# A long-convolution block in fp32 on one core: stores, networks and opening reordered, last results stored from ScalarE's queue

## The chip, the cores and the metric

One core of one Trainium2 chip. The metric is the device time of one execution in microseconds (us). Engines are named as the profile names them: PE is TensorE's matmuls, PEld its weight loads, DVE is VectorE, ACT is ScalarE, POOL is GpSimd, SP is SyncE, which here does nothing but issue DMAs.

## The reference

Input x is (8, 64, 64, 96): 8 images of 64 rows and 64 columns with 96 channels. D1 is 288.

```python
xn = srms(x)                              # x / (rms over the 96 channels + 1e-8)
u = silu(xn @ u_w.T + u_b)                # 96 -> 288
v = silu(xn @ v_w.T + v_b)                # 96 -> 288
# per channel, a causal+anticausal Toeplitz product along H and one along W:
out = tno(v, H-axis, rpe2...) + tno(v, W-axis, rpe1...)
out = (u * out) @ o_w.T + o_b + x         # 288 -> 96, plus the shortcut
```

`tno` is written in the reference with FFTs of length 128. Its coefficients come from `rpe_net`, a network with three layers of 256 that turns each of 128 relative positions into 288 coefficients: `h = relu(srms(h)) @ lw.T + lb`, three times, and then an output layer. There are two such networks, one for each axis.

## The kernel before, in words

Images go in two halves of 4. A half has 32 steps; a step t is one pair of rows of the 4 images, 4 x 128 tokens. Engines run separate instruction lists and meet at semaphores; the order on each engine is the order of the code. Five stretches follow one another on PE:

- **Phase A** (half 0, steps 0 to 31 in 8 chunks of CH = 4). For each step POOL scales x by the norms (`scale_a0`), PE transposes it (`transpose_x`, one step ahead), ACT copies the high part to `xh` (`high_x`), DVE makes the low part `xl` (`low_x`), PE projects in four pairs of banks (`project`, pairs 0 and 1 for v, 2 and 3 for u), and ACT applies silu. v stays in SBUF; u goes by `store_u` to DRAM, alternately from `u_out` and from place 2 of `u_in`. Norms of a chunk: POOL squares (`square_a0`), DVE sums (`sum_a0`) and runs 14 small pieces (`norms_a0`, `run`). The two networks ride along in the first four chunks: `rpe_sums`, `rpe_spreads`, `rpe_layers`, `rpe_result` on PE, `rpe_norm`, `rpe_finish`, `rpe_out` on DVE. Before the first step PE runs 12 + 34 + 8 idle transposes (`warm`).
- **Phase C, half 0**: 36 units of 8 channels. A unit is `along_columns`, the next unit's `transpose_v`, and `along_rows`. Its Toeplitz matrices are copied by DVE (`toeplitz`) from one of three stage buffers, filled by SP (`load_stage`) from the coefficients in DRAM. The stage buffers lie on the places of `u_in` named in `STAGE_PLACES`, `toepB[1]` lies on `u_out`. Results go back over v (ACT `evacuate_y`, and for the last unit two DVE copies that count `conv_crossed`). The norms of half 1 are computed on the side, a chunk every four units (`load_norms`, `sum_a1`, `norms_a1`).
- **body0**: for each step, gate (POOL multiplies u, reloaded into `u_in`, by the convolved v), transposition of the gated tile, output projection and `add_x` of half 0, mixed with the projections of half 1.
- **Phase C, half 1**, as for half 0.
- **body1**: gate, transposition, output projection and addition of half 1, 32 steps. u is reloaded three steps ahead into four places, x for the addition (`load_xe`) into four places `x_e1`, from which the result is stored.

All DMAs are issued by SP, one after another in the order of its list; an SP wait holds everything behind it. In body1 SP's list for step t is:

```python
sp.wait_ge(y_transposed, NCH * STEPS + NCH * t)
load_u(1, t + 3, r + 3)
if not first or r >= 2:
    store_out(1, t - 2, r + 2)      # waits for o_ready: add_x of step t - 2
if not first:
    sp.wait_ge(o_stored[1][r], 16 * c)
    load_xe(1, t, r)
```

The start of the gate of a half (`open_b`) does the first 256 channels of step 0 as soon as their units are convolved, the other 32 when the last unit is.

Of the kernel before, what the change touches and what calls it, by code (L numbers as in the profile page):

```python
# [33 lines left out]
D = 288  # L34
# [9 lines left out]
NCH = 3  # L44
# [14 lines left out]
def tno_kernel(nc, x, x_eT, u_wT, u_b, v_wT, v_b, o_wT, o_b, pos_w, pos_b, lwT, lb, out_wT, out_b, out):  # L59
# [7 lines left out]
    with ctx:  # L67
# [65 lines left out]
        STAGE_PLACES = ((0, 1, 3), (0, 1, 2))  # L133
# [84 lines left out]
        FIRST = 2  # L218
        WARM = (12, 34, 8)
# [31 lines left out]

        block = ctx.enter_context(nc.Block())

        @block.sync
        def _(sp):
# [5 lines left out]
            def tokens_of(array, half, step):  # L261

                j, first = step // (STEPS // 2), STEPS * half + 2 * (step % (STEPS // 2))
                return array[first:first + 2].rearrange("s e (j m) -> j e s m", j=2)[j]

# [5 lines left out]
            sp.dma_start(r_pw[:, 0], pos_w).then_inc(pos_loaded, 16)  # L271
            sp.dma_start(r_pw[:, 1], pos_b).then_inc(pos_loaded, 16)
# [58 lines left out]
            def store_out(half, t, r):  # L331
                k = r % (2, CH)[half]
                sp.wait_ge(o_ready, STEPS * half + t + 1)
                sp.dma_start(tokens_of(out, half, t), (x_e, x_e1)[half][:, k].rearrange("e (s m) -> e s m", s=2)
                             ).then_inc(o_stored[half][k], 16)

# [12 lines left out]
            def phase_a(c, first, last):  # L349
                if c + 3 < CHUNKS:  # L350
                    load_x_all(c + 3)
                for r in range(CH):
                    if last and r == 1:
                        sp.wait_ge(a_stored, 32 * A_PARTS)
                        for n in range(STAGES):
                            load_stage(0, n)
                    store_u(0, CH * c + r, u_tile(0, r), ua_stored[r % 2])
                    part = CH * (c - LAYERS - 1) + r
                    if 0 <= part < A_PARTS:
                        store_a(part)  # L360
# [29 lines left out]
            def phase_b0():  # L390
# [3 lines left out]
                def body(c, first, last):  # L394
                    for r in range(CH):
# [10 lines left out]
                        if not (first and r == 0):  # L406
                            store_out(0, t - 1, r + 1)
# [8 lines left out]
                store_out(0, STEPS - 1, STEPS - 1)  # L416

            def phase_b1():
                def body(c, first, last):
                    for r in range(CH):  # L420
# [4 lines left out]
                        if not first or r >= 2:  # L425
                            store_out(1, t - 2, r + 2)
# [5 lines left out]
                for t in range(STEPS - 2, STEPS):  # L432
                    store_out(1, t, t)
# [12 lines left out]
        def _(pool):  # L446
# [111 lines left out]
            def body1(c, first, last):  # L558
                for r in range(CH):
                    if not (last and r == CH - 1):  # L560
# [5 lines left out]
        def _(act):  # L566
            def high_x(xs, r, bank=X_BANK):
# [114 lines left out]
            chunks(act, body1)  # L682
# [3 lines left out]
        def _(dve):  # L686
# [128 lines left out]
            dve.wait_ge(x_all_loaded, 32)  # L815
# [426 lines left out]
```

## Time and profile before

| | |
|---|---|
| median of 3 runs | 775.45 us (774.66 to 776.88) |
| the profiled execution | 774.17 us, span 772.4 us |
| PE busy | 744.4 us (96%) |
| ACT busy | 532.1 us (69%) |
| DVE busy | 479.1 us (62%) |
| POOL busy | 280.9 us (36%) |
| DMA, mean | 209 GB/s, 161.15 MB |

The span is the time from the first to the last instruction of the program on the core. PE is busy almost throughout, so what matters is the time in which PE waits and the time in which its granted clock is at the lower level. "Idle before" in a row of a timeline is the wait of that engine ahead of the row, with what ended it.

### The profile page before, as it was taken

How to read it: one execution, taken by the hardware profiler on the slowest of the kernel's cores; microseconds unless marked ns; L12 is line 12 of the kernel's file. 1: busy time of each engine (PE TensorE's matmuls, PEld its weight loads, DVE VectorE, ACT ScalarE, POOL GpSimd, SP SyncE). 2: the span in 40 equal slices, each digit the busy share in tenths (PEclk: the TensorE clock that was granted, in tenths of full speed). 3: DMA queues.
4: the chain of work that ended last, by engine and by line, in shares of the span. 5: the costliest groups of instructions: out<-in, count | busy, mean ns of one | idle time of the engine just before them, and what ended most of it. 6: DMA issues, size and time to landing. Idle time of an engine off the chain costs nothing.

```text
span 772.4 us, 19174 instructions
## 1 busy us (share of the span) xinstructions
PE 744.4 (96%) x7202; PEld 679.2 (88%) x7202; DVE 479.1 (62%) x860; ACT 532.1 (69%) x864; POOL 280.9 (36%) x187
## 2 busy tenths in 40 slices
PE   8999999989999998899999999998999999899998
PEld 7899899988999998799999999988999999777886
DVE  7876655248889887444444444445554455488887
ACT  3566688756676665777777777774666666566775
POOL 4333442112122114555555554420000000488985
PEclk9999999999999999999999999999999999999999
DMA  8755576698988785588888988868555556589996
GB/s 195 207 159 168 166 188 188 195 218 182 205 200 181 168 179 154 158 276 270 264 272 268 271 271 269 267 164 214 133 137 137 130 129 152 173 249 313 344 331 201
DMA packets 132308, 161.15 MB, mean 209 GB/s; under 512 B 69772, under 2 KB 97420, under 8 KB 132236
## 3 DMA queue, kind: packets, MB, share of 16 engines
q1 hardware_dynamic: 132236, 160.15, 74.5%
q8 instruction: 50, 0.82, 0.5%
q14 instruction: 22, 0.18, 0.1%
HBM read 109.49 MB, written 50.63 MB: 207 GB/s over the span
## 4 chain that ended last, share of the span: by engine, by line
PE 86%; DVE 5%; DMA 4%; ACT 1%; issue 1%; POOL 1%; SPq 1%; POOLq 0%; ACTq 0%; DVEq 0%
PE ps L1035 23%; PE ps L1137 16%; PE ps L1058 11%; PE ps L1109 10%; PE ps L1048 10%; PE ps L1122 9%; PE ps L1024 3%; PE ps L1061 2%; DMA stage<-a_dram 1%; PE ps L1067 1%; DMA u_dram<-u_out 1%; DMA u_in<-u_dram 1%; DMA u_dram<-u_in 1%; POOL u_in L530 1%; DVE r_diag L735 1%
## 5 line engine op out<-in xcount | busy, mean ns | idle before, releaser
L530 POOL TENSOR_TENSOR u_in<-u_in,v 128x1152 f32<-128x1152 f32 (+2 forms) x66 | 174.7, 2653 | 153.0 <-DMA u_in<-u_dram 138.9
L934 DVE TENSOR_TENSOR g<-ps,g 128x512 fp32r<-128x512 f32 (+1 forms) x192 | 125.5, 680 | 49.4 <-ACT g L598 42.8
L883 DVE COPY toepB<-stage 64x512 f32<-64x512 f32 x144 | 102.5, 712 | 83.2 <-PE ps L1137 70.9
L1137 PE MATMUL ps<-toepB,vt 128*128 128x128 f32 x1152 | 141.4, 276 | 0.9 <-DVE toepB L883 0.9
L1137 PEld LDWEIGHTS ps<-toepB,vt 128*128 128x128 f32 x1152 | 135.9, 194 | 1.2 <-issue 1.2
L1035 PE MATMUL ps<-wv,xh 97*128 97x288 f32 x512 | 118.1, 306 | 4.2 <-DVE xl L790 4.2
L1035 PE MATMUL ps<-wu,xh 97*128 97x288 f32 x512 | 121.1, 302 | 0.0
L790 DVE TENSOR_TENSOR xl<-ps,xh 96x512 fp32r<-96x512 f32 x64 | 43.7, 683 | 117.3 <-ACT xh L570 117.3
L574 ACT ACTIVATE v<-ps 128x576 f32<-128x576 f32 (+1 forms) x128 | 83.5, 653 | 37.2 <-PE ps L1035 28.7
L1048 PE MATMUL ps<-ident,u_in 128*128 128x128 f32 (+1 forms) x768 | 100.9, 274 | 4.7 <-POOL u_in L530 3.5
L1058 PE MATMUL ps<-g,wo 128*96 128x512 f32 x384 | 102.7, 403 | 0.0
L626 ACT COPY vt<-ps 128x1024 f32<-128x1024 f32 x72 | 72.9, 1013 | 37.9 <-PE ps L1109 37.9
L1048 PEld LDWEIGHTS ps<-ident,u_in 128*128 128x128 f32 (+1 forms) x768 | 82.9, 127 | 14.5 <-issue 2.9
L1035 PEld LDWEIGHTS ps<-wu,xh 97*128 97x128 f32 x512 | 88.6, 191 | 2.8
L574 ACT ACTIVATE u_out<-ps 128x576 f32<-128x576 f32 x96 | 62.3, 652 | 41.8 <-PE ps L1035 35.0
L1035 PEld LDWEIGHTS ps<-wv,xh 97*128 97x128 f32 x512 | 85.8, 189 | 5.6 <-issue 3.4
L1122 PE MATMUL ps<-v,toepA 64*64 64x128 f32 x2304 | 83.0, 280 | 5.9 <-DVE toepA L877 3.6
L594 ACT CAST g<-ps 128x512 fp32r<-128x512 f32 x128 | 68.9, 590 | 27.5 <-PE ps L1048 27.5
L638 ACT COPY v<-ps 64x512 f32<-64x512 f32 x140 | 81.4, 582 | 3.4
L633 ACT COPY v<-ps 128x512 f32<-128x512 f32 x72 | 42.2, 587 | 58.4 <-PE ps L1137 58.4
L1122 PEld LDWEIGHTS ps<-v,toepA 64*64 64x64 f32 x2304 | 64.9, 132 | 14.7 <-issue 3.8
L1058 PEld LDWEIGHTS ps<-g,wo 128*96 128x96 f32 x384 | 60.0, 163 | 18.6
(83 smaller groups left out, 1053.3 us busy)
## 6 DMA issues: line engine op xcount, KB each, us to landing
stage<-a_dram SPq DMA_DIRECT2D x144, 256.0 KB, 4.3
u_in<-u_dram SPq DMA_DIRECT2D x64, 576.0 KB, 5.5
u_dram<-u_out SPq DMA_DIRECT2D x48, 576.0 KB, 3.3
x_e<-in_x_eT SPq DMA_DIRECT2D x64, 192.0 KB, 4.4
out<-x_e SPq DMA_DIRECT2D x64, 192.0 KB, 4.1
u_dram<-u_in SPq DMA_DIRECT2D x16, 576.0 KB, 3.3
x_n<-in_x SPq DMA_DIRECT2D x16, 384.0 KB, 5.6
xa<-in_x SPq DMA_DIRECT2D x64, 96.0 KB, 4.7
```

The lines of the kernel that those rows point to most:

```text
L530: return nc.gpsimd.tensor_tensor(out=tile, in0=tile, in1=v[:, start // 2:end // 2, bass.ds(t * NB, NB)].rearrange("p c n e -> p n c e"), o ...
L574: nc.scalar.activation(target, source, ACT.Silu).then_inc(silu_done, 1)
L626: nc.scalar.copy(vt[n % 2][:], ps[:, VT_BANK:VT_BANK + 2].rearrange("p b (c m) -> p (b c) m", m=P)).then_inc(vt_ready, 1)
L638: nc.scalar.copy(v[to, pair + pairs:pair + 2 * pairs], ps[of, bank + 1].rearrange("p (c e m) -> p c m e", e=2, m=P)).then_inc(conv_out, 1)
L883: nc.vector.tensor_copy(toepB[n % 2][rows, :, rows], stage[half][n % STAGES][rows, axis].rearrange("p k c -> p c k")[:, :, ::-1]).then_inc ...
L934: nc.vector.tensor_tensor(out=low, in0=ps[0:w, bank], in1=high.bitcast(f32), op=ALU.subtract).then_inc(gl_ready, 1)
L1035: last = nc.tensor.matmul(ps[:, bank + n % 2, 0:D], (xh, xl)[xp][r % 2][:, n * P:(n + 1) * P], w[:, wp], start=(k == 0), stop=(k == len(SP ...
L1048: last = nc.tensor.transpose(columns[:, n // 2, n % 2], u_in[:, r % CH, n, k * P:k * P + KW[k]], ident[:])
L1058: nc.tensor.matmul(ps[0:E, bank], wo[:, 2 * k + wp], tile[:, 2 * k + gp], start=(k + s == 0), stop=False)
L1109: last = nc.tensor.transpose(ps[:, VT_BANK + c // NB, (c % NB) * P:(c % NB + 1) * P], v[:, UNIT // 2 * n + c // 2, :, c % 2], (ident, swap ...
L1122: last = nc.tensor.matmul(ps[to, SET_BANK[n % 2] + b, c * P:(c + 1) * P], toepA[n % 2][of, ch], v[of, UNIT // 2 * n + ch // 2, :, ch % 2], ...
L1137: last = nc.tensor.matmul(ps[:, SET_BANK[n % 2] + c // NB, (c % NB) * P:(c % NB + 1) * P], vt[n % 2][:, c], toepB[n % 2][:, c], start=Fals ...
```

## The change

Part by part, in the order of the stretches:

1. **Opening.** The loads of `pos_w` and `pos_b` are issued by ACT instead of SP. DVE squares steps 2 and 3 only after POOL has scaled step 0. POOL scales steps 2 and 3 between the squares of chunk 1 instead of after them. On DVE the sum and the norms of chunk 1 come later: the sum after `low_x` of step 2, the 14 pieces after `rpe_norm(0)`.
2. **Networks.** On PE each network step comes after pair 1 of its step's projection instead of ahead of pair 0 (`networks`).
3. **End of phase A.** SP stores u of steps 29 and 30 ahead of the first stage loads that stood before them, and the third stage buffer is loaded after the store of step 30.
4. **Phase C, half 0.** The norms of half 1 start one unit later (`NORMS_FROM`); the reload of u into place 2 moves from unit 4 to unit 34; `low_x` of the first step of half 1 stands ahead of the last two DVE copies instead of behind them.
5. **Half 1.** The stage buffers lie on places 1, 2, 3 of `u_in`, so place 0 is loaded early instead of place 3; `open_b` gates the first 256 channels of steps 0 and 1 early.
6. **body1.** Results of half 1 are stored by ACT, at step t for step t - 3 (SP before: t - 2). ACT's loop over the chunks is written out.

```diff
-        STAGE_PLACES = ((0, 1, 3), (0, 1, 2))
+        STAGE_PLACES = ((0, 1, 3), (1, 2, 3))
...
+        NORMS_FROM = 4
...
+        def store_out(engine, half, t, r):
+            k = r % (2, CH)[half]
+            engine.wait_ge(o_ready, STEPS * half + t + 1)
+            engine.dma_start(tokens_of(out, half, t), (x_e, x_e1)[half][:, k].rearrange("e (s m) -> e s m", s=2)
+                             ).then_inc(o_stored[half][k], 16)
...
-            sp.dma_start(r_pw[:, 0], pos_w).then_inc(pos_loaded, 16)
-            sp.dma_start(r_pw[:, 1], pos_b).then_inc(pos_loaded, 16)
...
                 for r in range(CH):
+                    store_u(0, CH * c + r, u_tile(0, r), ua_stored[r % 2])
                     if last and r == 1:
                         sp.wait_ge(a_stored, 32 * A_PARTS)
-                        for n in range(STAGES):
+                        for n in range(2):
                             load_stage(0, n)
-                    store_u(0, CH * c + r, u_tile(0, r), ua_stored[r % 2])
+                    if last and r == 2:
+                        load_stage(0, 2)
...
                     load_stage(half, n)
-                    if half == 0 and n == STAGES + 1:
+                    if half == 0 and n == NORMS_FROM + 1:
                         for k in range(2):
                             sp.wait_ge(ua_stored[k], 16 * (STEPS // 2))
+                        load_norms(0)
+                    if half == 0 and n % 4 == 0 and n > NORMS_FROM:
+                        load_norms((n - NORMS_FROM) // 4)
+                    if half == 0 and n == UNITS - 2:
                         load_u(0, 2, 2)
-                        load_norms(0)
-                    if half == 0 and n % 4 == 3 and 0 < n // 4 < CHUNKS:
-                        load_norms(n // 4)
...
                     sp.wait_ge(ub_stored, 16 * STEPS)
-                    load_u(1, 3, 3)
+                    load_u(1, 0, 0)
...
                         if t == STEPS - 1:
                             sp.wait_ge(y_transposed, NCH * t)
-                            for n in range(STAGES):
+                            for n in range(2):
                                 load_stage(1, n)
+                            sp.wait_ge(y_transposed, NCH * (t + 1))
+                            load_stage(1, 2)
...
-                        if not first or r >= 2:
-                            store_out(1, t - 2, r + 2)
                         if not first:
                             sp.wait_ge(o_stored[1][r], 16 * c)
                             load_xe(1, t, r)
...
-                for t in range(STEPS - 2, STEPS):
-                    store_out(1, t, t)
...
-            for r in range(CH):
-                square_a0(1, r)
+            for r in range(FIRST, CH):
+                scale_a0(r, 0, r)
+                for k in range(2 * (r - FIRST), 2 * (r - FIRST) + 2):
+                    square_a0(1, k)
...
-                    if not (first and r < FIRST):
+                    if not first:
                         scale_a0(CH * c + r, c, r)
...
-                gate(half, 0, 0, 1, 0, EARLY).then_inc(ug_part, 1)
+                for t in range(1 + half):
+                    gate(half, t, t, 1, 0, EARLY).then_inc(ug_part, 1)
                 conv_through(pool, half, UNITS - 1)
-                pool.wait_ge(ug_part, half + 1)
-                gate(half, 0, 0, 1, EARLY, D).then_inc(ug_ready, 1)
+                for t in range(1 + half):
+                    pool.wait_ge(ug_part, half + t + 1)
+                    gate(half, t, t, 1, EARLY, D).then_inc(ug_ready, 1)
...
+            act.dma_start(r_pw[:, 0], pos_w).then_inc(pos_loaded, 16)
+            act.dma_start(r_pw[:, 1], pos_b).then_inc(pos_loaded, 16)
...
                     t = CH * c + r
+                    if not first or r == CH - 1:
+                        store_out(act, 1, t - 3, r + 1)
                     for k in range(NCH):
                         high_g(STEPS + t, k, NCH * (r % 2) + k, g1[r % 2], 0 if first and r < 2 else STEPS + t - 1)
...
-            chunks(act, body1)
+            for c in range(CHUNKS):
+                body1(c, c == 0, c == CHUNKS - 1)
+            for t in range(STEPS - 3, STEPS):
+                store_out(act, 1, t, t)
...
             dve.wait_ge(x_all_loaded, 32)
+            dve.wait_ge(x_scaled, 1)
             squares_of(FIRST, CH - FIRST)
...
-                    if first and r == 0:
+                    if first and r == 1:
                         sum_a0(1)
...
                     if networks and r == 2:
                         rpe_norm(c)
+                    if first and r == 2:
+                        run(pieces)
...
                 if half == 0:
                     set_x_rows(0)
+                    low_x(STEPS, 0)
                 dve.wait_ge(conv_done, UNITS * (half + 1))
...
-                if half == 0:
-                    low_x(STEPS, 0)
...
                         project(0, t, r, pair)
                         if opening and pair == 1:
                             transpose_x(t + 1, r + 1)
+                        if pair == 1:
+                            networks(c, r)
```

`networks(c, r)` calls the same four functions under the same conditions as the lines that it replaces; only the second `rpe_result` stays ahead of the projection.

## Rows read from the trace of the kernel before

**Rows 1.** The waits of PE: engine, line and releaser, us in total, times, longest.
```profile
PE ps L1035 <- DVE xl L790: 4.2, 3, 2.4
PE ps L992 <- DVE r_diag L735: 4.0, 3, 1.5
...
PE ps L1048 <- POOL u_in L530: 3.5, 3, 1.9
PE ps L1122 <- ACT u_out L574: 2.3, 1, 2.3
...
PE ps L1048 <- DVE g L934: 1.2, 1, 1.2
PE ps L1137 <- DVE toepB L883: 0.9, 1, 0.9
PE ps L1024 <- POOL xa L463: 0.8, 2, 0.6
```

**Rows 2.** Busy time by stretch: us, PE, PEld, DVE, ACT, POOL, PEclk, DMA share, GB/s.
```profile
22.00:25.00 3.00, 3.00 (x14) 2.97 (x15) 2.93 (x6) 1.68 (x3) 0.45 (x1) 0.50 0.89 158
159.00:161.00 2.00, 2.00 (x12) 2.00 (x11) 0.44 (x1) 0.65 (x1) 0.35 (x1) 0.50 0.97 235
303.00:307.00 4.00, 1.58 (x14) 1.42 (x13) 2.75 (x5) 0.59 (x1) 1.49 (x2) 1.00 0.59 160
673.50:676.50 3.00, 3.00 (x14) 2.58 (x15) 1.38 (x2) 1.67 (x3) 3.00 (x2) 0.56 0.36 141
705.44:764.37 58.93, 58.93 (x383) 47.49 (x381) 52.18 (x81) 42.24 (x80) 53.64 (x20) 1.00 1.00 321
```

**Rows 3.** Timeline of PE in the opening: start, us, instruction, idle before.
```profile
6.75 6.30 PE L1067 MATMUL ps<-ident 128*128 128x128 f32 x34
...
30.72 0.64 PE L1024 MATMUL ps<-ident,xa 128*96 128x128 f32 x4 [0.24 <-POOL xa L463]
```

**Rows 4.** Timeline of DVE in the opening.
```profile
14.81 2.20 DVE L718 TENSOR_SCALAR n_tmp<-n_tmp 128x8 f32<-128x8 f32 x1
...
17.83 0.17 DVE L699 TENSOR_SCALAR n_tmp<-n_tmp 128x10 int32<-128x10 int32 x1
...
20.70 0.20 DVE L720 RECIPROCAL rn<-n_tmp 128x8 f32<-128x8 f32 x1
...
22.01 1.74 DVE L741 TENSOR_REDUCE n_tmp<-x_sq 128x16 f32<-128x1536 f32 x1
```

**Rows 5.** Timeline of POOL in the opening.
```profile
14.59 3.18 POOL L476 TENSOR_TENSOR x_sq<-free_rows 128x384 f32<-128x384 f32 x4
```

**Rows 6.** SP's DMA issues at the end of phase A.
```profile
144.37 4.05 SPq L346 DMA_DIRECT2D stage<-a_dram  x6
...
157.40 0.32 SPq L323 DMA_DIRECT2D u_dram<-u_out  x1
```

**Rows 7.** The chain that ended last, at 148 and at 670 us: start, us, what.
```profile
148.47 7.69 DMA u_dram<-u_out
...
670.33 3.10 POOL u_in L530 x2
```

**Rows 8.** Timeline of DVE at both ends of phase C, half 0.
```profile
160.56 1.45 DVE L883 COPY toepB<-stage 64x512 f32<-64x512 f32 x2 [4.51 <-DMA u_dram<-u_out]
...
303.96 1.41 DVE L918 COPY v<-ps 64x512 f32<-64x512 f32 x2 [2.29 <-PE ps L1137]
```

**Rows 9.** Timeline of PE in unit 1 of phase C, half 0.
```profile
164.96 1.95 PE L1137 MATMUL ps<-toepB,vt 128*128 128x128 f32 x16
```

**Rows 10.** Timeline of POOL at the end of phase C, half 1.
```profile
660.31 2.42 POOL L530 TENSOR_TENSOR u_in<-u_in,v 128x1024 f32<-128x1024 f32 x1 [129.28 <-DMA u_in<-u_dram]
```

**Rows 11.** Line L318, the reloads of u in body1.
```profile
DMA to landing us min/median/max: 3.7/5.8/7.2
```

**Rows 12.** Line L334, the stores of results in body1.
```profile
DMA to landing us min/median/max: 2.1/4.0/5.8
```

**Rows 13.** Timeline of ACT in one step of body1.
```profile
717.69 1.08 ACT L594 CAST g<-ps 128x512 fp32r<-128x512 f32 x2 [0.81 <-PE ps L1048]
```

More of the change, by code:

```diff
@@ L250, in conv_through, with tokens_of @@
                 engine.wait_ge(conv_crossed, 2 * (half + 1))
+        def tokens_of(array, half, step):
+            j, first = step // (STEPS // 2), STEPS * half + 2 * (step % (STEPS // 2))
+            return array[first:first + 2].rearrange("s e (j m) -> j e s m", j=2)[j]
+        def store_out(engine, half, t, r):
[3 more added lines that the diff above has]
+                             ).then_inc(o_stored[half][k], 16)
         block = ctx.enter_context(nc.Block())
@@ L259, in rows_of @@
                 return x[first:first + 2 * steps].rearrange("s (q c) (j i e) -> j i c (s q) e", q=2, j=2, i=2)[j, i]
-            def tokens_of(array, half, step):
-                j, first = step // (STEPS // 2), STEPS * half + 2 * (step % (STEPS // 2))
-                return array[first:first + 2].rearrange("s e (j m) -> j e s m", j=2)[j]
             def load_x_all(c):
@@ L329, in load_xe @@
                              ).then_inc(xe_loaded[half][k], 16)
[L331 to L335, printed above, removed]
             def load_stage(half, n):
@@ L406, in body @@
                         if not (first and r == 0):
-                            store_out(0, t - 1, r + 1)
+                            store_out(sp, 0, t - 1, r + 1)
                         if t == STEPS - 1:
                             sp.wait_ge(y_transposed, NCH * t)
-                            for n in range(STAGES):
+                            for n in range(2):
                                 load_stage(1, n)
+                            sp.wait_ge(y_transposed, NCH * (t + 1))
+                            load_stage(1, 2)
                         store_u(1, t, u_out, ub_stored)
@@ L415, in phase_b0 @@
                     body(c, c == 0, c == CHUNKS - 1)
-                store_out(0, STEPS - 1, STEPS - 1)
+                store_out(sp, 0, STEPS - 1, STEPS - 1)
             def phase_b1():
@@ L559, in body1 @@
                 for r in range(CH):
-                    if not (last and r == CH - 1):
+                    if not (last and r == CH - 1) and not (first and r == 0):
                         gate(1, CH * c + (r + 1), r + 1, c + 1 + (r + 1) // CH).then_inc(ug_ready, 1)
@@ L831, in phase_a @@
                         pieces = norms_a0(c + 1, c if networks and not first else None)
-                    if r < 2 and not last:
+                    if r < 2 and not last and not first:
                         half_way = len(pieces) // 2
-                        if first:
-                            half_way = (0, len(pieces))[r]
-                            run(pieces[0:half_way])
-                        else:
-                            run(pieces[half_way * r:half_way * (r + 1)])
+                        run(pieces[half_way * r:half_way * (r + 1)])
                     if networks and r == 2:
                         rpe_norm(c)
+                    if first and r == 2:
+                        run(pieces)
                     if networks and r == 3:
@@ L903, in phase_c @@
                         toeplitz(0, n + 2)
-                    if half == 0 and n % 4 == 3 and n // 4 < CHUNKS:
-                        sum_a1(n // 4)
-                        pieces = iter(norms_a1(n // 4))
-                    if half == 0 and n >= 3:
+                    if half == 0 and n % 4 == 0 and n >= NORMS_FROM:
+                        sum_a1((n - NORMS_FROM) // 4)
+                        pieces = iter(norms_a1((n - NORMS_FROM) // 4))
+                    if half == 0 and n >= NORMS_FROM:
                         run(itertools.islice(pieces, 4))
@@ L1062, in project_out, with networks @@
                                          start=False, stop=True).then_inc(o_projected, 1)
+            def networks(c, r):
+                if c <= LAYERS and r == 0 and c:
+                    rpe_sums(c)
+                if c <= LAYERS and r == 2:
+                    rpe_spreads(c)
+                if c < LAYERS and r == 3:
+                    rpe_layers(c)
+                if c == LAYERS and r == 3:
+                    rpe_result(0)
             def warm(count):
@@ L1084, in phase_a @@
                         transpose_x(t + 1, r + 1)
-                    if c <= LAYERS and r == 0 and c:
-                        rpe_sums(c)
-                    if c <= LAYERS and r == 2:
-                        rpe_spreads(c)
-                    if c < LAYERS and r == 3:
-                        rpe_layers(c)
-                    if c == LAYERS and r == 3:
-                        rpe_result(0)
                     if c == LAYERS + 1 and r == 0:
```

## The prediction

> **What bounds the kernel now.** I read the waits of PE first, because PE is busy 96% of the span: nothing but its idle time and its clock can give much back. The waits add up to some 25 us [rows 1], each with the engine that ended it, and the change can be held against them row by row. Then I read busy time by stretch for the clock: after some waits PE runs at 1.2 instead of 2.4 GHz for about 3.4 us (granted clock 0.50 to 0.56), which costs about 1.7 us more each time, while the stretch at 303 keeps 1.00 across a wait of 2.4 us [rows 2]. Last come the timelines around each wait, to see what is late next. In body1 two things stand at their limit at once: PE is never idle (58.93 us for 20 steps, 2.95 us a step) and the DMA share is 1.00 [rows 2].
>
> **Opening and networks: +0.5 us.** Moving the two small loads to ACT lets SP issue x about 0.9 us sooner. That buys nothing by itself: PE is held by its 34 idle transposes until 13.05 [rows 3], and their number stays. If the small loads came later from ACT, DVE's first squares would wait, and the same cover holds for about 1 us. What changes is the order behind it. POOL's squares of chunk 1 ran from 14.59 to 17.77 [rows 5], and one DVE piece beside them takes 2.20 us where the same kind takes 0.17 free of them [rows 4]. With the squares moved away, DVE's next `low_x` is in time and PE loses neither its wait of 1.15 us (one of the three in the first row) nor the slow clock of 22 to 25 (1.65 us), nor the 0.6 and 0.2 us for POOL's scaling [rows 1, 2]. So PE reaches the transposition of step 4 at about 30.7 - 3.6 = 27.1 [rows 3].
>
> But that step needs the norms of chunk 1, and they come later. The norms of steps 2 and 3 were there at 20.9 [rows 4]; now at about 19.7, since `low_x` of step 1 stands between the pieces and still waits for ACT's copy; the bounds are 18.3 (all 2.6 us that two pieces lost beside POOL) and 20.9. From there: six POOL instructions of 0.8 (3.18 / 4 [rows 5]), 4.8; the sum, 1.74 [rows 4]; `low_x` and `rpe_norm`, 0.7 each; 14 pieces, which took 5.4 us beside POOL (from about 24.4, behind sum and `low_x`, to 29.8, one scaling before 30.72) and would take 3.0 alone at some 0.21; the squares of chunk 2 still cover their first 2 us, so 4.4; a scaling, 0.8. Together 13.2: PE transposes step 4 at 32.9 instead of 30.7. Its new wait is 5.8 us, and I add 1.7 for the slow clock behind it. Gained 3.6, lost 7.5: 3.9 us behind.
>
> The networks give most of it back. The three waits for `r_diag` sum to 4.0 us [rows 1]. With each network step 12 matmuls (1.6 us) later, DVE's pieces start only about 0.5 us later, because there they wait for DVE's own sum and `low_x` longer than for PE's sums; so about 1.1 of each 1.3 goes, 3.4 in all. Left is a loss of 0.5 us, with bounds of a loss of 3.4 (norms at 20.9, a second slow stretch) and a gain of 2.6 (norms at 18.3, no slow clock).
>
> **End of phase A: -1.2 us.** SP issues six stage loads from 144.37 for 4.05 us [rows 6] ahead of the store of step 29, which then takes 7.69 us [rows 7]; ACT waits for that buffer and PE for ACT, 2.3 us [rows 1]. Now the store goes out first, at about 147.6 (one step after the store of step 28, the issue just ahead of the row), and the wait is gone. Next late is `toepB[1]`, which lies on `u_out` and needs the last store. That store was issued at 157.40 [rows 6] and had landed by 160.56 [rows 8]: 3.2 us uncrowded. Now it is issued at about 154, but the stages start 3.2 us later and are still ahead of it; its landing lies between 157.2 (3.2 later) and 161.7 (7.69 later); I take 161.0, near the crowded row. POOL's zeroing and DVE's copies (1.45 [rows 8]) follow, so unit 1's row product starts at 163.0 instead of 164.96 [rows 9]: 2.0 earlier, but behind a wait of 2.2 us, as long as the one that put the clock at 0.50 by 159 to 161 [rows 2], so I take off 1.7. The reload of u leaves the crowd of loads that made `toepB` late in unit 5: 0.9 [rows 1]. 2.0 - 1.7 + 0.9 = 1.2; bounds 0 and 5.1 (landing at 157.2, no wait).
>
> **Into body0: -1.9 us.** PE waits 2.4 us for `low_x`, which DVE runs behind two copies that start at 303.96 and take 1.41, after DVE has idled 2.29 [rows 8]. `low_x` (0.7) fits into that idle time, as ACT copies its input before the last unit ends. Pair 0 starts 2.4 sooner; pair 1 still needs the copies (305.37) and so ends at 306.3 instead of 308.2. The wait of 1.2 for `g` [rows 1] moves with it. Gain 1.9. The later norms cost nothing while x of this step, loaded about 4 us later than before, still lands before the last unit; I count 3 us to spare. If not, 0.5.
>
> **Into phase C, half 1: 0.** SP still sends the stages behind the store of step 30 and its wait for DVE. The third stage's extra wait is for the transpositions of step 31, which end before SP gets there.
>
> **Into body1: -3.7 us.** POOL's last gate of step 0 and the whole gate of step 1 stand together, 3.10 us from 670.33 [rows 7]; PE waits 1.3 and 1.9 us (of 3.5 [rows 1]) and then runs at 0.56 [rows 2], which costs 1.8. Of step 1 only 32 of 288 channels remain, about 0.4 us, if its early part is done: u of place 1 is issued at the same point as u of place 0 before, whose gate started at 660.31 and took 2.42 [rows 10], so it ends near 663, 7 us before it matters. The wait of 1.3 stays; waits of that size (the `r_diag` ones) went without a slow clock, so I count 1.9 + 1.8. Bound below: 1.9.
>
> **body1: 0; the end: +0.2.** An issue on ACT fits into its idle 0.81 us a step [rows 13]. SP no longer waits for DVE ahead of each reload, but it waits for a store that goes out a step later: in sum nothing. At the end the last three stores go out closer together, 0.2 (0 to 0.6).
>
> **Sum.** -0.5 + 1.2 + 1.9 + 3.7 - 0.2 = 6.1 us, from the profiled execution's 774.17 to 768.1. That execution lies 1.3 us under the median of the runs; against 775.45 the same sum gives 769.3, and that is the forecast. 0.3%, 2.3 us, is about what a measurement of this kernel tells from no change.
>
> **The rivals.**
> - *The opening loses.* Its bound of -3.4, and 0.9 at the end of phase A: -3.4 + 0.9 + 1.9 + 3.7 - 0.2 = 2.9, so 772.6. For it: squares and norms of chunk 1 are one chain now. Against: three PE waits of 1.3 really go.
> - *The stores tie body1 down* (slower). The x load of step t waits for the store of t - 4, and the next reload of u stands behind it. A reload has about 3.5 steps, 10.3 us, until PE needs it gated: landing 5.8 [rows 11], gate 2.7 (53.64 / 20 [rows 2]), 0.2 of handing over; 1.6 to spare, 0.2 at the longest landing, 7.2. The store leaves about 4.3 us ahead of the reload's turn; with 0.5 for the x load's issue it delays the reload by 0.2 at its median of 4.0, by 2.0 at 5.8 [rows 12]. The point is a delay plus landing above 7.4. With stores of 5.2 and reloads of 6.5 each of 28 steps grows by 0.5, 14 us: 783. For it: the DMA share of 1.00. Against: both numbers must be well over their medians. The Trainium skill ("DMA: Bandwidth & Descriptors", section "Queues, rings and completion order") says that ACT and SP own a ring each and that a DMA engine takes turns between them. By that rule the stores would not stand behind the reloads and land nearer to their minimum, 2.1, and this rival would fall away; no row here shows two queues at once.
> - *The waits stay, their releasers change.* Place 1 or x lands late, or the last store at 161.7: -0.5 + 0.5 + 0.5 + 1.9 - 0.2 = 2.2, so 773.2.
> - *Less is lost than I count.* No slow clock in the opening or at unit 1 (1.7 each), the last store 1.5 earlier: 6.1 + 4.9 = 11.0, so 764.5.
>
> **Chances.** Forecast 0.56 (its own range 766 to 772), opening loses 0.15, body1 tied 0.10, waits stay 0.07, less lost 0.12. Over the cases: faster 0.79 (0.56 + 0.12 + 0.09 + 0.02), same 0.13, slower 0.08. The range is 763.5 to 774.5: it leaves out the slower rival and the edges of the bounds.
>
> **What would show it.** Opening: PE idle 5 to 6 us ahead of step 4's transposition near 33, no wait for `r_diag` over 0.5. Phase C: no wait for `u_out`, a wait of about 2 for `toepB` or the zeroing in unit 1, none in unit 5. Into body0: no wait for `xl` at 304 over 0.1. Into body1: step 1 transposed right behind step 0. Wrong if PE idles in body1's steady part, if the opening ends more than 3 us later or earlier than before, or if DVE's early `low_x` finds no input.

## The result, and the profile after

The changed kernel takes 774.02 us (median; 770.63 to 776.35) where the kernel before, on the same chips, takes 776.15 (773.55 to 782.36). The ratio is 0.9965, with a 95% interval from 0.9952 to 0.9979: about 2.7 us faster, just past what a measurement of this kernel can tell from no change (2.3). The forecast was 6.1 us. The profiled execution took 772.61 us, its span is 770.7.

The waits of PE in the changed kernel (engine, line and releaser, us in total, times, longest), to be held against [rows 1]:

```profile
PE ps L1036 <- POOL xa L463: 6.0, 1, 6.0
PE ps L1139 <- DVE toepA L890: 3.8, 2, 3.0
PE ps L1004 <- DVE r_diag L749: 2.7, 3, 0.9
...
PE ps L1154 <- POOL toepB L517: 1.9, 1, 1.9
PE ps L1060 <- POOL u_in L533: 1.8, 2, 1.3
...
PE ps L997 <- DVE free_rows L774: 1.1, 1, 1.1
PE ps L1047 <- DVE xl L804: 1.1, 2, 0.6
```

The wait for `u_out` is gone, that for `u_in` went from 3.5 to 1.8, those for `xl` shrank. In their place stands one new wait of 6.0 for the scaled x of step 4, one of 1.9 for `toepB` in unit 1, and a small one of 1.1 in the warm-up. The three waits for `r_diag` are still there.

The same in order of time, on PE's timeline (start, us, instruction, count, idle before):

```profile
33.77 1.09 PE L1036 MATMUL ps<-ident,xa 128*96 128x128 f32 x4 [5.97 <-POOL xa L463]
37.54 2.62 PE L1015 MATMUL ps<-free_rows 128*128 128x128 f32 x16
41.62 0.60 PE L1036 MATMUL ps<-ident,xa 128*96 128x128 f32 x4
...
52.90 0.71 PE L1004 MATMUL ps<-r_diag,r_ones 128*128 128x128 f32 x4 [0.91 <-DVE r_diag L749]
...
157.50 0.63 PE L1126 MATMUL ps<-ident,v 128*128 128x128 f32 x4
...
167.57 2.83 PE L1154 MATMUL ps<-toepB,vt 128*128 128x128 f32 x16 [1.86 <-POOL toepB L517]
...
307.51 0.37 PE L1047 MATMUL ps<-wv,xh 97*128 97x288 f32 x1 [0.46 <-DVE xl L804]
...
524.69 1.98 PE L1139 MATMUL ps<-v,toepA 64*64 64x128 f32 x32 [3.03 <-DVE toepA L890]
...
673.02 1.91 PE L1060 MATMUL ps<-ident,u_in 128*32 128x128 f32 x16 [1.32 <-POOL u_in L533]
676.39 1.47 PE L1060 MATMUL ps<-ident,u_in 128*128 128x128 f32 x12
```

The rows at 33.77 and 41.62 are the transpositions of steps 4 and 5. Step 4 stood at 30.72 before [rows 3]. The row at 157.50 is the transposition of V's first unit, which ends phase A; I use its start as a mark below. In the row at 673.02 the rest of step 0 (4 instructions) and all of step 1 (12) stand together: step 1 no longer waits.

The clock behind two of these waits (us, PE, PEld, DVE, ACT, POOL, PEclk, DMA share, GB/s):

```profile
34.00:38.00 4.00, 4.00 (x19) 3.97 (x19) 0.69 (x1) 1.46 (x3) 0.50 (x1) 0.50 0.24 98
...
525.00:528.00 3.00, 3.00 (x39) 2.67 (x32) 1.99 (x4) 0.00 (x0) 0.00 (x0) 0.50 1.06 295
528.00:531.00 3.00, 3.00 (x18) 3.00 (x17) 1.36 (x2) 1.01 (x1) 1.25 (x2) 0.59 1.01 252
```

Granted clock 0.50 is 1.2 GHz; in the last row the clock comes back to 2.4 GHz near its end. The first stretch is the one expected behind step 4's wait, and the first run of `rpe_layers` falls into it (2.62 us for 16 matmuls, where its later runs take 1.95).

### The profile page after: what moved, and what is told of

Its sections match the earlier page's. It is cut to its first block, busy times and chain, and to the rows that moved or that the text cites. A ratio compares the mean times of both kernels' runs of the same rounds, so it can differ in the third digit from the quotient of the medians.

```text
span 770.7 us, 19106 instructions
## 1 busy us (share of the span) xinstructions
PE 743.8 (97%) x7202; PEld 679.4 (88%) x7202; DVE 485.6 (63%) x860; ACT 531.7 (69%) x864; POOL 279.8 (36%) x188
## 4 chain that ended last, share of the span: by engine, by line
PE 85%; DVE 6%; DMA 4%; POOL 2%; issue 2%; ACT 1%; SPq 0%; ACTq 0%; POOLq 0%; DVEq 0%
PE ps L1047 22%; PE ps L1154 16%; PE ps L1070 10%; PE ps L1126 10%; PE ps L1060 10%; PE ps L1139 10%; PE ps L1036 3%; PE ps L1073 2%; DMA u_dram<-u_out 1%; DMA out<-x_e 1%; DMA u_in<-u_dram 1%; PE ps L1015 1%; POOL x_sq L476 1%; DMA stage<-a_dram 1%; DVE r_diag L749 1%
## 5 line engine op out<-in xcount | busy, mean ns | idle before, releaser
L896 DVE COPY toepB<-stage 64x512 f32<-64x512 f32 x144 | 105.5, 733 | 82.0 <-PE ps L1154 73.3
L1047 PE MATMUL ps<-wv,xl 97*128 97x288 f32 x256 | 76.1, 297 | 0.0
```

The lines of the kernel that those rows point to most:

```text
L896: nc.vector.tensor_copy(toepB[n % 2][rows, :, rows], stage[half][n % STAGES][rows, axis].rearrange("p k c -> p c k")[:, :, ::-1]).then_inc ...
L1047: last = nc.tensor.matmul(ps[:, bank + n % 2, 0:D], (xh, xl)[xp][r % 2][:, n * P:(n + 1) * P], w[:, wp], start=(k == 0), stop=(k == len(SP ...
```

## The experiments

Three theories were open. **The opening:** parts 1 and 2 (opening, networks) lost far more than the 0.5 us put, and parts 3 to 6 gained about what was put. **The later parts:** parts 3 to 6 brought less, because the waits they remove come back elsewhere. **The stores:** ACT's stores in body1 cost what the early gates gave. In the table "step 4" and "V" are the starts of the transposition of step 4 and of V's first unit, in the profiled execution.

| kernel | median us | ratio to before, 95% | step 4 | V | span |
|---|---|---|---|---|---|
| before, as first profiled | 775.45 | 1 | 30.72 | 153.48 | 772.4 |
| before_once_more | 780.83 (one run) | | 34.19 | 156.53 | 778.9 |
| opening_alone | 779.90 | 1.0017 (0.9996 to 1.0038) | 34.23 | 158.29 | 777.9 |
| changed | 774.02 | 0.9965 (0.9952 to 0.9979) | 33.77 | 157.50 | 770.7 |
| changed_once_more | 773.99 | 0.9962 (0.9941 to 0.9983) | 33.73 | 157.53 | 771.1 |
| small_loads_on_SP | 773.21 | 0.9937 (0.9914 to 0.9960) | 34.50 | 158.35 | 772.6 |
| new_opening_old_networks | 773.61 | 0.9952 (0.9931 to 0.9974) | 34.16 | 159.23 | 772.6 |
| old_opening_old_networks | 770.88 | 0.9907 (0.9876 to 0.9939) | 33.12 | 155.50 | 769.2 |
| old_opening_new_networks | 770.09 | 0.9881 (0.9842 to 0.9920) | 34.25 | 155.64 | 770.3 |
| new_opening_late_squares | 771.08 | 0.9901 (0.9863 to 0.9938) | 31.68 | 156.04 | 771.1 |
| spreads_behind_last_pair | 769.93 | 0.9915 (0.9882 to 0.9948) | 33.30 | 153.50 | 765.9 |
| body1_stores_on_SP | 774.19 | 0.9957 (0.9938 to 0.9977) | 34.44 | 158.53 | 773.1 |
| old_opening_late_squares | 766.80 | 0.9845 (0.9814 to 0.9876) | 29.20 | 152.58 | 765.2 |
| old_opening_late_squares_late_load | 762.18 | 0.9813 (0.9788 to 0.9839) | 29.70 | 147.60 | 759.7 |

The kernel before has medians from 775 to 779 us on the chips of these runs, so kernels are compared by their ratios to it or by stretches of their traces.

### Parts 1 and 2 taken away, and alone

old_opening_old_networks is the changed kernel with these edits undone:

```diff
+            sp.dma_start(r_pw[:, 0], pos_w).then_inc(pos_loaded, 16)
+            sp.dma_start(r_pw[:, 1], pos_b).then_inc(pos_loaded, 16)
...
-            for r in range(FIRST, CH):
-                scale_a0(r, 0, r)
-                for k in range(2 * (r - FIRST), 2 * (r - FIRST) + 2):
-                    square_a0(1, k)
+            for r in range(CH):
+                square_a0(1, r)
...
-            dve.wait_ge(x_scaled, 1)
...
-                    if first and r == 2:
-                        run(pieces)
...
-                        if pair == 1:
-                            networks(c, r)
+                    networks(c, r)
```

> The changed kernel with the opening (small loads on SP, DVE's and POOL's order) and the place of the networks as before; the stores, runs, gates and ACT's stores of the change stay. Theory: the opening and the networks lost 4.0 us (transposition of V's first unit 153.5 before, 157.5 after) and the rest gained 5.7, so this kernel is 5 to 6 us under the kernel before (ratio 0.9926 to 0.9935), 4 under the changed one, and V's first transposition stands at 153.5 again. Rival: the later parts gain only what PE waited for later, and a phase A that ends 4 us earlier meets the stage loads and the stores less far along, so that the waits of phase C come back; then it stays within 2 us of the changed kernel, at 0.996 to 0.994.

Measured: a ratio of 0.9907, 7.2 us under the kernel before (4.7 to 9.6), against 2.7 for the whole change. That is near the 6.6 that the prediction put for parts 3 to 6 alone, so the theory of the opening holds and its rival, which kept this kernel at 0.994 to 0.996, is out. Its mark does not hold: V stands at 155.5, not 153.5, with the very opening of the kernel before.

opening_alone is the kernel before with parts 1 and 2 only, and before_once_more is the kernel before, unchanged.

> The kernel before with the change's opening and place of the networks alone (small loads on ACT, DVE's and POOL's order, networks behind pair 1); stores, runs, gates as before. Theory: this part loses time, V's first transposition at about 157.5 against 153.5 in the profiled execution before and about 155.5 in the two kernels with the old opening; the time is 2 to 4 us above the kernel before (ratio 1.0026 to 1.005). Rival (the prediction): it loses 0.5 us, ratio 1.000 to 1.001. Second rival: the part that ends later is hidden by the waits at the end of phase A (2.3 us for u_out), which then shrink: V's transposition late, but the ratio below 1.001.

> The kernel before, unchanged, for a second profile of its opening. In the first, step 4's transposition came at 30.72; in the two kernels with the same opening it came at 33.1 and 34.3, held by POOL's square of chunk 2, which waits for that chunk's load with the scaling of step 3 behind it. Theory: the opening before is not the same in each execution, since that load lands between 24.5 and 25.7 and DVE's pieces meet POOL's squares differently; step 4 comes between 30.7 and 34. Rival: the first profile is the rule and the later parts of the change delay the opening; step 4 comes at 30.7 to 31.0 again.

Measured: with parts 1 and 2 alone the kernel is 1.3 us slower (-0.3 to +3.0). This run by itself shows no cost: its interval holds zero, the 0.5 us of the prediction and the lower half of the theory's 2 to 4. The wait for `u_out`, which the second rival had shrink, is 2.2 us against 2.3. The second profile of before settles the mark; step 4 stands at 34.19 in it. POOL's timeline in it:

```profile
25.86 0.82 POOL L476 TENSOR_TENSOR x_sq<-free_rows 128x384 f32<-128x384 f32 x1 [3.93 <-DMA free_rows<-in_x]
26.64 0.83 POOL L463 TENSOR_TENSOR xa<-free_rows,rn 128x384 f32<-128x384 f32 x1
```

and PE's:

```profile
27.53 1.09 PE L1024 MATMUL ps<-ident,xa 128*96 128x128 f32 x4 [3.31 <-POOL xa L463]
34.19 0.60 PE L1024 MATMUL ps<-ident,xa 128*96 128x128 f32 x4
...
156.53 0.63 PE L1109 MATMUL ps<-ident,v 128*128 128x128 f32 x4
```

POOL's first square of chunk 2 waits for that chunk's load, and the scaling of step 3 stands behind it in POOL's queue. In this execution PE waited 3.31 us for that scaling and ran at the lower clock behind it; in the first profile the same wait was 0.56 and no slow stretch followed it (the one slow stretch there, at 22 to 25 [rows 2], lies ahead of it). So the opening before is not one time: over the three profiles with it and the old networks, V stands at 153.48, 155.50 and 156.53, mean 155.2. With the change it stands at 157.50, 157.53, 158.29 and (body1_stores_on_SP) 158.53, mean 158.0. Parts 1 and 2 lose 2.8 us by the means of these marks, and between 1.0 and 5.1 by single profiles. By the times they cost 1.3 us alone and 4.5 beside the other parts (0.9965 against 0.9907); the marks lie between.

### The networks and the small loads by themselves

old_opening_new_networks leaves `networks` behind pair 1 and undoes the rest of the edits above; new_opening_old_networks undoes `networks` alone.

> The changed kernel with the old opening, but the networks behind pair 1. Theory: the late start is the opening's own, and the networks' move gives back about 0.4 us a chunk: V's first transposition at 152.3 (153.5 - 1.2), 769 us. Rival (the prediction's term): with the opening on time the pieces start early enough, the three waits for r_diag fall from 1.3 to about 0.2 each, and V's first transposition is at 150.1. Second rival: the networks' move itself costs time, because sums and spreads behind pair 1 come later to DVE: V's first transposition later than 153.5.

> The changed kernel with the networks ahead of the projections, as before. Theory: the opening alone loses about 5 us and the networks give back 1.2, so V's first transposition is at about 158.7 (157.5 after the whole change) and the time about 1.2 us above the changed kernel. Rival: the networks' move costs here, since the layers now run in the slow clock behind step 4's wait; without it V's first transposition is at 157.0 or earlier, and the time below the changed kernel's.

Measured from the transposition of step 5 to V's mark, where the networks run: 116.94 us with the old networks and 115.93 with the new under the old opening (38.56 to 155.50, 39.71 to 155.64); 116.95 and 115.88 under the new one (42.28 to 159.23, 41.62 to 157.50). The move gives back 1.0 and 1.1 us whatever the opening, where 3.4 was put. Both rivals, 3.4 and a cost, are out by this measure. V's mark itself, 155.64 under the old opening, missed the theory's 152.3, as step 4 stood at 34.25 in that execution: PE had waited 4.19 us for the scaling of step 3. The times cannot tell 1 us here: with the old networks the ratio was to be 1.2 us above the changed kernel's 0.9965 and is 0.9952, and the intervals overlap.

small_loads_on_SP issues `pos_w` and `pos_b` from SP ahead of x again.

> The changed kernel with the two small loads ahead of x on SP, as before. Theory: beside x's loads they landed 1.2 us later on ACT's queue and held PE's first network sums inside the warm sequence; back on SP the first projection is at 14.97 instead of 15.50, and 0.5 us of it lasts to the end of phase A (157.0 instead of 157.5). Rival: the 0.5 us goes again in step 4's wait for the chain of chunk 1's norms, which hangs on x and POOL: the wait grows to 6.5 and the end of phase A stays at 157.5.

Measured: the wait of 1.1 us in the warm-up went, but the first projection came at 15.16, 0.3 us earlier than in the changed kernel and not 0.5, and V at 158.35, 0.9 later. The 0.5 us I had laid to these loads is not there at the end. Nor did the rival come as written, as step 4's wait stayed at 5.95. In this execution the 34 idle transposes took 3.91 us instead of 5.77, PE then waited 1.72 and 1.80 us, and its clock was at the lower level from 15.9 to 19.3. DVE's `low_x` of step 1 came at 19.28 instead of 18.55, and these 0.7 us are in step 4's start.

### Why the networks give little

spreads_behind_last_pair:

```diff
-                        if pair == 1:
+                        if pair == (1, 1, PAIRS - 1, 1)[r]:
                             networks(c, r)
```

> The changed kernel with the networks' spreads behind the last pair of their step instead of pair 1, 12 matmuls (1.6 us) later. Theory: the waits for r_diag fell only from 1.3 to 0.9 each because DVE's pieces wait for PE's sums, which the change moved by the same 1.6 us as the spreads; with the spreads alone moved further the three waits (2.7 us) go and V's first transposition is 2.5 us earlier than in the changed kernel, 155.0. Rival: the pieces are late for another cause (POOL beside them), rpe_norm and the layers are then late in their turn, PE waits ahead of the layers instead, and less than 1 us is gained.

Measured: no wait for `r_diag` is left, V is at 153.50, 4.0 us earlier, and the ratio is 0.9915. Of the 4.0, 0.5 lie ahead of step 4; from step 5 on it is 3.4 (112.5 instead of 115.9), more than the 2.7 us of the waits. It lies in the three steps with the spreads: from the transposition of step 7 to that of step 8 it takes 4.05 us instead of 5.24, 1.2 less at a wait of 0.9, and the two later places show the same. DVE's timeline in the changed kernel shows why the first move did so little:

```profile
40.27 1.13 DVE L791 TENSOR_SCALAR free_rows<-ps,r_lb 128x128 f32<-128x128 f32 x4 [4.07 <-PE ps L1015]
...
43.70 0.68 DVE L804 TENSOR_TENSOR xl<-ps,xh 96x512 fp32r<-96x512 f32 x1
44.73 0.16 DVE L742 TENSOR_SCALAR n_tmp<-ps 128x2 f32<-128x2 f32 x1 [0.35 <-PE ps L997]
...
51.13 1.71 DVE L749 TENSOR_SCALAR r_diag<-ident,n_tmp 128x128 f32<-128x128 f32 x2
```

The last two instructions with the new opening and the old networks (new_opening_old_networks):

```profile
43.69 0.69 DVE L804 TENSOR_TENSOR xl<-ps,xh 96x512 fp32r<-96x512 f32 x1 [1.41 <-ACT xh L578]
44.30 0.15 DVE L742 TENSOR_SCALAR n_tmp<-ps 128x2 f32<-128x2 f32 x1
```

With the old networks DVE has 1.41 us to spare ahead of `low_x` and reads PE's sums without a wait, 2.0 us after the transposition of step 5 (42.28). In the changed kernel DVE waits 4.07 us for PE's layers at 40.27 (`rpe_finish`), and its sum and `low_x` run right behind. At 44.73 it waits another 0.35 for PE's sums, so the pieces start 3.1 us after that transposition (41.62): 1.1 later. They then take 6.4 us up to `r_diag` instead of 6.2. Layers and sums moved behind pair 1 like the spreads that need the result. Consumer and producer moved together, so of the 1.6 us only 0.3 were gained at each of the three places: the waits went from 1.2 to 0.9.

### What holds step 4

new_opening_late_squares moves POOL's squares of chunk 2 behind the scalings of steps 4 and 5, and DVE's sum of them to chunk 1; old_opening_late_squares does that with the old opening and the spreads behind the last pair.

```diff
-                    if c < CHUNKS - 2:
-                        for k in (((), (), (0,), (1, 2, 3)) if first else ((), (0,), (1,), (2, 3)))[r]:
+                    if c == 1 and r < 2:
+                        for k in (2 * r, 2 * r + 1):
+                            square_a0(2, k)
+                    if 0 < c < CHUNKS - 2:
+                        for k in (((), (), (0,), (1, 2, 3)) if c == 1 else ((), (0,), (1,), (2, 3)))[r]:
                             square_a0(c + 2, k)
```

> The changed kernel with POOL's squares of chunk 2 moved from behind step 3's scaling to behind the scalings of steps 4 and 5 (and DVE's sum of them to chunk 1, ahead of its pieces). Theory: DVE's 14 pieces of chunk 1 took 4.8 us because POOL squared beside them for the first 2.1; alone they take 3.0, so rn is there at about 31.0 and step 4 is transposed at 32 instead of 33.8; 1.5 to 2 us less at the end of phase A and 772 us. Rival: the pieces are slow for a cause of their own, rn stays at 32.8; then the squares, now later, delay step 6 and the time rises by up to 2 us.

Measured: the first piece and the last on DVE are

```profile
27.51 0.17 DVE L735 TENSOR_SCALAR n_tmp<-n_tmp 128x16 f32<-128x16 f32 x1
...
30.46 0.25 DVE L737 RECIPROCAL rn<-n_tmp 128x16 f32<-128x16 f32 x1
```

3.2 us from start to end. The changed kernel needs 4.8, with POOL squaring beside the first three pieces (26.98 to 30.16):

```profile
28.01 0.61 DVE L732 TENSOR_SCALAR n_tmp<-n_tmp 128x16 f32<-128x16 f32 x1
28.65 0.75 DVE L712 TENSOR_SCALAR n_tmp<-n_tmp 128x16 int32<-128x16 int32 x1
29.44 0.75 DVE L713 TENSOR_SCALAR n_tmp<-n_tmp 128x16 int32<-128x16 int32 x1
...
32.56 0.25 DVE L734 RECIPROCAL rn<-n_tmp 128x16 f32<-128x16 f32 x1
```

Step 4 comes at 31.68, V 1.5 us earlier, and the ratio is 0.9901, further down than 1.5 us account for. The theory's marks hold.

> The changed kernel with the old opening, the networks behind pair 1 with the spreads behind the last pair, and POOL's squares of chunk 2 behind the scalings of steps 4 and 5. Theory: POOL's scaling of step 3 no longer stands behind the load of chunk 2, the pieces of chunk 1 run free of POOL, and r_diag is there before the spreads: step 3 is transposed at 22.8, step 4 by 28.5, no wait for r_diag over 0.3, V's first transposition at 149 to 150, and the time 5 us or more under the changed kernel (ratio to the kernel before 0.984 to 0.989). Rival: PE then meets the next late thing (low_x, the loads of later chunks, or the stage loads and stores at the end of phase A), and no more than 2 us of it lasts to the end: 0.988 to 0.992.

Measured: step 3 at 25.14 (not 22.8), step 4 at 29.2, V at 152.58, ratio 0.9845. The waits for `r_diag` are gone. Behind step 4 a wait stands that the theory had not: PE for ACT, 2.27 us at 32.87, and ACT for the store of step 0. That is the "next late thing" of the rival, yet more than its 2 us last to the end, and the ratio lies where the theory had it.

old_opening_late_squares_late_load takes that wait away:

```diff
-                if c + 3 < CHUNKS:
-                    load_x_all(c + 3)
                 for r in range(CH):
+                    if r == (2 if first else 0) and c + 3 < CHUNKS:
+                        load_x_all(c + 3)
                     store_u(0, CH * c + r, u_tile(0, r), ua_stored[r % 2])
```

> The kernel old_opening_late_squares with SP's load of chunk 3 moved from ahead of the store of step 0 to ahead of the store of step 2. Theory: in step 4 PE waited 2.3 us for ACT, ACT for the store of step 0, which stood on SP behind that load and the load's wait for chunk 2 until 26.2; issued at about 23 it lands by 29, the wait and the slow clock behind it go, step 5 is transposed at about 36 instead of 40.1, and the time is 2 to 4 us under that kernel, 6 to 8 under the changed one. Rival: the stores then crowd the load of chunk 2, POOL's squares and DVE's sum come later, and it gains less than 1 us.

Measured, on PE's timeline:

```profile
29.70 0.60 PE L1039 MATMUL ps<-ident,xa 128*96 128x128 f32 x4
35.13 0.60 PE L1039 MATMUL ps<-ident,xa 128*96 128x128 f32 x4
...
147.60 0.63 PE L1129 MATMUL ps<-ident,v 128*128 128x128 f32 x4
```

Step 5 moved from 40.09 to 35.13 and V by 5.0 us. Of the way from step 4 to step 5, 10.89 us before and 5.43 now, the wait was 2.27; the rest is the clock, which stood at the lower level from 32.4 to 39.3. The ratio is 0.9813: 762.18 us, the fastest of these kernels, 11.8 us under the changed one measured beside it (773.99), where 6 to 8 were put. Against old_opening_late_squares it is 2.5 us less by the ratios, with intervals that overlap, so how much of the 5.0 lasts to the end stays open.

### Steadiness, and the stores

> The changed kernel, unchanged, for a second profile and a second ratio beside the kernels below. Theory: its opening is steady, since step 4 hangs on the chain of chunk 1's norms and not on a load: step 4's transposition at 33.7 to 34.5, V's first transposition at 157.5 to 158.5, and the ratio to the kernel before 0.994 to 0.998. Rival: its first profile was as lucky as that of the kernel before; then V's first transposition lies at 159 or later, and the ratio nearer to 1.

Measured: both marks agree with the first profile within 0.05 us, the ratio with the first within 0.0003. The new opening hangs on a chain of engines: V's mark lies within 1.0 us in its four profiles. The old one hung on a load: 3.1 us in three profiles.

body1_stores_on_SP stores body1's results from SP again (`store_out(sp, 1, t - 2, r + 2)`, ahead of the load for the same buffer).

> The changed kernel with the stores of body1's results from SP as before (two steps behind instead of three). Theory: the stores' queue neither costs nor gives anything that lasts: from step 0's transposition of body1 to the end it stays at 200 us plus or minus 1, and the time within 1 us of the changed kernel. Rival (the prediction's slower one): ACT's stores delay the reloads of u and cost part of what the early gates gave; with SP's stores body1 is 1 to 3 us shorter. Second rival: SP's stores held the loads, the waits for u_in of the kernel before (four, 3.7 us) come back and body1 is 1 to 3 us longer.

Measured: 0.9957 against 0.9962, the same. From body1's first transposition to the end of the span it takes 100.85 us, against 100.03 in both profiles of the changed kernel (the expectation had it as 200). The ten profiles with ACT's stores spread over more than that: from step 2 to the end they take 93.7 to 95.9 us, and here it is 95.1. So neither rival's 1 to 3 us is shown. The two queues do show in the landings (issue, engine, count, KB each, median us to landing, from 700 to 760 us), first the changed kernel:

```profile
u_in<-u_dram SPq DMA_DIRECT2D x19, 576.0 KB, 6.4
...
out<-x_e ACTq DMA_DIRECT2D x20, 192.0 KB, 5.4
```

then the one with its stores on SP:

```profile
u_in<-u_dram SPq DMA_DIRECT2D x19, 576.0 KB, 5.9
out<-x_e SPq DMA_DIRECT2D x20, 192.0 KB, 4.3
```

The stores' difference is seen again: 4.2 to 4.3 us in the four profiles with SP's stores, 4.3 to 5.7 in the ten with ACT's. The reloads' ranges overlap: 5.8 to 6.3 and 5.4 to 6.8. And the edit moves the stores by a step (t - 2 to t - 3) as well as by a queue, so which of the two makes them land later is not shown.

## Why the prediction was wrong, step by step

**The step that failed is the second half of "Opening and networks": the networks were to give back 3.4 us and gave 1.0 to 1.1.** The prediction had DVE's pieces start only about 0.5 us later when the networks move by 1.6, since there they wait for DVE's own sum and `low_x`. But that sum stands behind `rpe_finish`, which waits for PE's layers, and these moved too. Under the same opening the pieces start 1.1 us later, 0.3 to 0.4 of it a wait for PE's sums, and run 0.2 longer. So 0.3 of each wait went where 1.1 was put. Against the first profile the three waits fell from 4.0 [rows 1] to 2.7 us. With the spreads alone moved further, the waits went.

**The first half was near in size, but held against one profile of an uneven opening.** Step 4's wait was put at 5.8 us with the transposition at 32.9; they are 5.97 and 33.77. The slow clock behind it was put at 1.7 us; from the transposition of step 4 to that of step 5 it takes 7.85 us instead of 5.47, and since it is 5.46 with the networks moved under the old opening, the clock's part is 2.4 us: it fell to the lower level at 32.1, while PE still waited, and stayed there for 6.8 us. In all "3.9 us behind" is 5.4 against the first profile of before and 3.5 against the mean of its three openings (36.19, 39.59 and 38.56 for step 5). That the opening before is itself uneven by 3 us was no part of the prediction, which took one profile for the rule; the agreement with the mean is luck. Against that profile V ends 4.0 us later, past the 3 that the prediction named as a sign of being wrong.

**End of phase A and into body0: 3.1 put, 2.8 measured.** From V's mark to the first product with `toepA` of half 1 it took 370.31, 371.39 and 369.99 us with the old parts 3 to 6, and 367.19, 367.93 and 368.01 with the new (changed kernel, changed_once_more and body1_stores_on_SP). The wait for `u_out` went, the predicted wait in unit 1 came (1.86 for 2.2) at the clock predicted, unit 5 is free. `low_x` was in time but for 0.46.

**Into phase C, half 1: 0 put, a loss of 0.9 measured.** From that product to body1's first transposition it took 144.8 us in three profiles before, 146.0, 145.6 and 145.7 after. The wait ahead of it is no longer than before (3.03 and 3.65 against 3.65), but the clock stays low longer, as four windows show, first two of the kernel before and then two of the changed one:

```profile
523.00:524.00 1.00, 0.21 (x4) 0.24 (x8) 0.99 (x2) 0.00 (x0) 0.00 (x0) 0.83 1.07 238
527.00:528.00 1.00, 1.00 (x11) 1.00 (x10) 0.00 (x0) 0.51 (x1) 0.00 (x0) 0.96 1.15 371
...
523.00:524.00 1.00, 0.00 (x0) 0.00 (x0) 0.09 (x1) 0.00 (x0) 0.00 (x0) 0.82 1.07 326
530.00:531.00 1.00, 1.00 (x9) 1.00 (x8) 0.97 (x2) 0.00 (x0) 0.94 (x2) 0.77 0.90 153
```

Before, the clock fell at 523.7, when the wait was over (523.79), and was back at 527.1. In the changed kernel it fell at 523.6 with PE still idle until 524.69, and was back only at 530.5. All fourteen traces divide so. In seven the clock fell 1.0 to 2.0 us ahead of this product, was low for 6.8 us, and the stretch took 145.5 to 146.0. In the other seven, four of them with the new stage places, it fell at most 0.2 us ahead, was low for 3.4, and the stretch took 144.8 to 145.0. So the 0.9 is the clock, and the new places do not bring it by themselves. The prediction put this stretch at 0 and did not ask when in the wait the clock falls.

**Into body1: 3.7 put, 3.8 measured.** From step 0's transposition to step 2's it took 9.5 us before and takes 5.7, in every profile. The wait of 1.3 stays and the clock stays up, as put.

**body1 and the end: 0 and -0.2 put.** From step 2 to the end of the span: 94.3, 96.6 and 95.3 before, 94.3 and 94.3 after. The rival in which the stores tie body1 down did not come. But the reason against it that I drew from a rule of the Trainium skill ("DMA: Bandwidth & Descriptors", "Queues, rings and completion order"), that a DMA engine takes turns between the rings of SP and ACT, did not come either: I had the stores land nearer to 2.1 us. They landed at 5.4, against 4.3 from SP; the measurement decides, and no run here shows the turns themselves. The reloads' 6.4 and the gate's 2.7 still fit into the 10.3 us of 3.5 steps that the prediction counted.

Put together: -2.8 + 2.8 - 0.9 + 3.8 + 0 = 2.9 us, against 2.7 by the ratio. So close an agreement is partly luck: the 0 for body1 is that of the first profile, and the mean of the three before (95.4) would make it +1.1. The rival "the opening loses" (772.6) named the place and nearly the size, with a chance of 0.15, but not the mechanism: it had the norms of steps 2 and 3 at 20.9 and a second slow stretch, while they were there at 20.2 and the networks' term failed. The predicted sum less the 2.3 us that the networks did not give and the 0.9 of half 1 is also 2.9.

## What to carry to other kernels

When a consumer is moved later to spare it a wait, look whether its producer's own input moves with it: only a move between the two opens the distance. Before a sum is made against one profile, look which waits in it end on a DMA, because such a stretch may stand elsewhere in the next execution. A wait can bring a stretch at the lower clock, 3.4 us long in some executions and 6.8 in others, so its price is better taken from several traces. And a load issued early in an in-order queue holds all that is behind it: with one load moved behind two stores phase A ended 5.0 us earlier in the profiles, 2.5 us by the ratios.

## What the hardware showed that I had not expected

- With the DMA engines full, the stores of body1 landed no sooner from a second queue: 4.3 to 5.7 us in ten profiles, against 4.2 to 4.3 in the four with all transfers on SP's queue.
- Two loads of 2 KB issued by ACT at the start, beside SP's loads of x, landed after 1.7 and 2.9 us; issued by SP ahead of x they took 1.6 and 1.7.
- DVE's small pieces (0.17 to 0.25 us alone) took 0.6 to 0.75 each beside POOL's squares. All fourteen in a row took 4.8 us, and 3.2 once the squares were moved.
- A wait of 3.3 us in the opening was followed by the lower clock in one execution, and a wait of 0.6 at the same place by none. After waits of 3.0 to 3.9 us ahead of phase C of half 1 the clock was low for 3.4 us in seven traces and for 6.8 in seven, the latter where it had fallen at least 1.0 us before PE went on.
